# An image layer of attention and a frequency filter on eight cores: x folded before it is normalized, and three steps moved

## The chip, the cores and the metric

One Trainium2 chip, a program on all 8 of its cores; each core works on one image of the batch and the cores exchange nothing. The metric is the device time in microseconds (us) of the slowest core, as the median of several executions. The engines of a core are named PE (TensorE, matrix products), ACT (ScalarE), DVE (VectorE), POOL (GpSimd) and SP (SyncE, which here only issues DMAs). A queue's name ends in q: SPq is SP's own sequence of instructions.

## The reference

Cut to what is computed, for one image x of 768 channels by 32 x 32 points (N = 1024):

```python
def reference(x, w_qkv, b_qkv, w_proj, b_proj, w1, b1, w2, b2):
    x = x + attention(gn(x))      # 12 heads of 64, scale 64**-0.5, softmax over 1024 tokens,
                                  # qkv = t @ w_qkv + b_qkv ; out = o @ w_proj + b_proj
    x = x + fourier(gn(x))
    return x

def gn(v, G=32, eps=1e-5):        # 32 groups of 24 channels
    return (g - mean(g)) / sqrt(var(g) + eps)

def fourier(x):                   # 8 blocks of 96 channels
    xf = rfft2(x, norm='ortho')
    xr, xi = complex_mul(xf, w1) + b1
    mask = sqrt(xr*xr + xi*xi + 1e-08) > 0.01
    xr, xi = complex_mul((xr*mask, xi*mask), w2) + b2
    return irfft2(xr + i*xi, norm='ortho')
```

The second `gn` is the one that the change is about: its mean and standard deviation are those of x1 = x + attention, per group of 24 channels.

## The kernel before, in words

Every product is made of three: each operand is split into a high part (ACT copies it into the type fp32r) and a low part (DVE or POOL subtracts the high part from the original), and PE adds high x high, high x low and low x high. So each tile passes PE, ACT, DVE, PE. Inside a core four stages follow one another; the order of work inside each engine's queue is the program's, and semaphores tie the queues together.

*q/k/v stage* (`qkv_stage`, until about 182 us). x is normalized by the first `gn`; 48 items of 18 matmuls (L589, L592), in 9 chunks of the weight. The six row tiles of a chunk's weight are split by ACT and DVE while the chunk before it runs: `split_weights` is called once per chunk, at the chunk's second item. The first attention steps lie already between the last items (row maxima L191, L225). At its end SP issues `v_load` for two of the three slots of v.

*Attention* (`attend_stage`, to about 447). 12 heads of 8 steps c; in a step PE does scores (L237, L238) and weighted sums (L720 to L722), ACT the exponential (L248) and its high part (L256), DVE the low part (L265) and row maxima. SP loads q, k, v, shifts and denominators. Beside this the filter's weights w1, w2 are split for a block per head: ACT's `filter_high` (L752 to L756, five evictions) at step c == SIDE, POOL the low parts and the stores to the scratch w_scr.

*Projection* (`project_stage`, to 508.3). Twelve items s (channel tile m = s // 2, half h = s % 2) of 18 matmuls; for each, DVE adds bias and residual into x1 (L1027, wait for `p_mm_done`, count `p_add_done`) and takes statistics. PE writes items into a ring of five PSUM banks. ACT and POOL meanwhile split the projection weight (POOL L973) and the four tiles `df` of the forward transform's matrix ("D tiles": SP loads one of two staging slots, ACT copies L995, POOL subtracts L976, SP loads the next). After item 5 the group statistics of the first three channel tiles are made: `GroupStats` alternates small steps, `vector_1/3/5/7` on DVE, `tensor_2/4` on PE, `scalar_6` on ACT (a square root, with its table load L143). Then three tiles of x1 are normalized (L1040) and folded: `fold_step` (L865, L869, L872) takes sums and differences of the image's upper and lower half, then of its left and right half, six operations a tile, on DVE for two tiles and on POOL for one. PE transposes the folded x in eight tiles (L888) into the bank pair ps_t; ACT evicts each (L894), DVE takes the low part (L899), and the transpose two places later waits for that low part.

*Filter* (`filter_stage`, to the end). Two turns, k = 0, 1, of three channel tiles (four blocks j of 96 channels) each. The order of steps is written out by hand in `ORDER`: F forward transform (PE L1224, ACT eviction L1315, DVE low part L1399), A first weight (L1242, ACT L1326), M mask (L1407, L1409), H hidden (L1336, L1415), B second weight (L1260), I inverse transform (L1279), E its unfolding, T transposes of the next turn, G the `GroupStats` steps of the second three tiles, D the split of the inverse matrices (ACT L1360, POOL L1493), N the normalizing of the second three tiles (L1391, DVE), which POOL folds behind it. SP loads w1 (L1157) and w2 (L1167) of each block, the inverse matrices in one piece, and stores the output. A step's small letter is a step of the turn before.

## Time and profile before

| | |
|---|---|
| median of 3 runs | 639.42 us (638.25 to 642.67) |
| profiled execution | 638.07 us |
| its slowest core's span | 636.3 us (core 6) |
| spans of cores 0 to 7 | 631.8, 635.7, 632.7, 631.2, 634.1, 635.4, 636.3, 627.8 us |
| mean granted clock of cores 0 to 7 | 0.983, 0.977, 0.985, 0.987, 0.985, 0.983, 0.980, 0.989 |
| PE busy (page, core with a span of 635.4) | 604.8 us, 95% |
| DVE busy | 443.9 us, 70% |
| ACT busy | 385.0 us, 61% |
| POOL busy | 133.2 us, 21% |

The granted clock is the share of full speed (2.4 GHz) at which TensorE was allowed to run; its other level is half of that. The page is of one core, the rows below are of core 6, in microseconds from its own start. In a timeline row the first two numbers are start and length; a bracket gives the engine's idle time ahead of it and what ended that. A length of several equal instructions, x18 for instance, is of all of them together.

### The profile page before, as it was taken

Reading aid. Unit: us, or ns where it says so; the run is one execution under the profiler, and the core shown is the slowest. Engines: PE = TensorE matmul, PEld = TensorE weight load, DVE = VectorE, ACT = ScalarE, POOL = GpSimd, SP = SyncE. Lnnn points to the kernel's source line nnn. Section 1 sums busy time; section 2 is a strip of 40 time slices with the busy share of each in tenths; the row PEclk is TensorE's granted clock in tenths of the full one; section 3 lists DMA queues with packets and bytes.
Section 4 is the critical chain, followed back from the end, with each engine's and each line's share of the span. In section 5 each row is a group of like instructions: output and inputs, shape, how many; then the busy total and the mean of one; then the engine's idle time right before and its main releaser. Section 6 shows DMA issues by size and latency. Waiting matters only on the chain.

```text
span 635.4 us, 8823 instructions; the slowest of 8 cores (627.8 to 636.3 us)
## 1 busy us (share of the span) xinstructions
PE 604.8 (95%) x3179; PEld 500.5 (79%) x3179; DVE 443.9 (70%) x646; ACT 385.0 (61%) x634; POOL 133.2 (21%) x141
## 2 busy tenths in 40 slices
PE   5999999999989999999999999999989888899996
PEld 4889999787877777776777777777768687899985
DVE  4854323544257888887888888875777779786775
ACT  2554321323358998887889898899701245855761
POOL 3100000000030033112213202020546049324015
PEclk8899999999999999999999999999999898899999
DMA  8277989573365684486386367100160071032002
GB/s 233 71 227 227 260 180 246 186 215 114 121 171 146 148 176 125 86 179 144 65 190 161 71 145 163 40 17 18 47 213 27 1 205 30 16 104 86 1 2 99
DMA packets 62018, 78.74 MB, mean 124 GB/s; under 512 B 10100, under 2 KB 44788, under 8 KB 61848
## 3 DMA queue, kind: packets, MB, share of 16 engines
q1 hardware_dynamic: 60104, 72.76, 43.5%
q0 software_dynamic: 1872, 5.43, 3.3%
q8 instruction: 25, 0.41, 0.3%
q14 instruction: 17, 0.14, 0.1%
HBM read 51.83 MB, written 26.29 MB: 123 GB/s over the span
## 4 chain that ended last, share of the span: by engine, by line
PE 78%; DVE 8%; ACT 5%; issue 3%; POOL 2%; DMA 2%; POOLq 0%; SPq 0%; ACTq 0%; DVEq 0%
PE a_ps L589 14%; PE a_ps L592 8%; PE a_ps_m L191 6%; PE a_ps L237 6%; PE a_ps L722 6%; PE a_ps L721 6%; PE a_ps L720 6%; PE a_ps L238 6%; PE f_ps_b L1260 4%; PE f_ps_i L1279 4%; PE f_ps_f L1224 3%; PE f_ps_a L1242 3%; PE p_ps L1059 2%; POOL p_wl L973 2%; ACT x L248 1%
## 5 line engine op out<-in xcount | busy, mean ns | idle before, releaser
L225 DVE TENSOR_REDUCE a_mx<-a_ps_m 128x1 fp32r<-128x1024 f32 x96 | 117.1, 1220 | 34.4 <-PE a_ps_m L191 34.1
L265 DVE TENSOR_TENSOR a_pl<-x,xt 128x1024 fp32r<-128x1024 f32 x96 | 117.4, 1223 | 16.2 <-ACT xt L256 16.1
L248 ACT ACTIVATE x<-a_ps 128x1024 f32<-128x1024 f32 x96 | 97.9, 1020 | 28.8 <-PE a_ps L238 24.6
L256 ACT ACTIVATE xt<-x 128x1024 fp32r<-128x1024 f32 x96 | 101.7, 1059 | 2.8
L589 PE MATMUL a_ps<-vd,xt 128*128 128x512 f32 x288 | 87.3, 391 | 0.0
L237 PE MATMUL a_ps<-a_q,a_k 128*128 128x512 f32 x192 | 76.4, 398 | 3.2 <-ACT x L248 1.6
L720 PE MATMUL a_ps<-xt,vd 128*128 128x512 f32 x192 | 75.4, 393 | 0.5 <-ACT x L283 0.5
L722 PE MATMUL a_ps<-a_pl,vd 128*128 128x512 f32 x192 | 75.7, 394 | 0.0
L721 PE MATMUL a_ps<-xt,vd 128*64 128x512 f32 x192 | 75.5, 393 | 0.0
L238 PE MATMUL a_ps<-a_q,a_k 128*128 128x512 f32 x192 | 75.3, 392 | 0.0
L589 PEld LDWEIGHTS a_ps<-vd,xt 128*128 128x128 f32 x288 | 53.9, 188 | 11.8 <-issue 0.3
L191 PE MATMUL a_ps_m<-a_k,a_q 128*128 128x512 f32 x192 | 60.2, 395 | 1.3 <-DVE a_mx L225 1.3
L479 ACT ACTIVATE x<-a_ps,q_bias 128x512 fp32r<-128x512 f32 x24 | 16.3, 688 | 62.8 <-PE a_ps L589 62.8
L589 PE MATMUL a_ps<-rb,xt 128*128 128x512 f32 x144 | 54.1, 389 | 0.0
L592 PE MATMUL a_ps<-xt,vd 128*128 128x256 f32 x288 | 51.9, 283 | 0.0
L565 DVE SCALAR_TENSOR_TENSOR x<-a_ps,q_bias,x 128x512 fp32r<-128x512 f32 x24 | 17.8, 750 | 47.3 <-ACT x L479 47.3
L722 PEld LDWEIGHTS a_ps<-a_pl,vd 128*128 128x128 f32 x192 | 36.0, 188 | 18.3
L237 PEld LDWEIGHTS a_ps<-a_q,a_k 128*128 128x128 f32 x192 | 36.0, 188 | 11.8 <-issue 2.2
L592 PEld LDWEIGHTS a_ps<-xt,vd 128*128 128x128 f32 x288 | 45.0, 192 | 0.2
L191 PEld LDWEIGHTS a_ps_m<-a_k,a_q 128*128 128x128 f32 x192 | 35.2, 188 | 11.1 <-issue 2.5
L720 PEld LDWEIGHTS a_ps<-xt,vd 128*128 128x128 f32 x192 | 36.0, 188 | 9.6 <-issue 0.7
L238 PEld LDWEIGHTS a_ps<-a_q,a_k 128*128 128x128 f32 x192 | 36.1, 188 | 8.0
(170 smaller groups left out, 1062.9 us busy)
## 6 DMA issues: line engine op xcount, KB each, us to landing
qk_scr<-x SPq DMA_DIRECT2D x24, 512.0 KB, 3.6
a_q<-qk_scr SPq DMA_DIRECT2D x36, 256.0 KB, 6.6
a_k<-qk_scr SPq DMA_DIRECT2D x36, 256.0 KB, 7.6
wp<-in_L_conv_w_qkv SPq DMA_DIRECT2D x8, 768.0 KB, 7.8
v_scr<-x SPq DMA_DIRECT2D x24, 256.0 KB, 5.3
vd<-v_scr SPq DMA_DIRECT2D x12, 512.0 KB, 9.3
w_scr<-xt POOLq DMA_DIRECT2D x8, 509.2 KB, 6.8
rb<-rec_scr SPq DMA_DIRECT2D x12, 256.0 KB, 3.9
```

The source lines that it names most:

```text
L191: mm = pe.matmul(att.ps_m[:, h], att.q1[:, r, c * P:(c + 1) * P], att.k1[:, r, h], start=True, stop=True)
L225: dve.reduce_max(att.mx[:, r, c:c + 1], att.ps_m[:, :], axis=AX.X).then_inc(att.max_read, 1)
L237: pe.matmul(att.ps_s[:, s % RS, h], att.k1[:, r, c * P:(c + 1) * P], att.q1[:, r, h], start=True, stop=False)
L238: mm = pe.matmul(att.ps_s[:, s % RS, h], att.k2[:, r, c * P:(c + 1) * P], att.q2[:, r, h], start=False, stop=True)
L248: act.activation(att.prob[:, s % RP, :], att.ps_s[:, s % RS, :], ACT.Exp, scale=1 / math.sqrt(D)).then_inc(att.exp_done, 1)
L256: act.activation(att.ph[:, s % RP, :], att.prob[:, s % RP, :], ACT.Copy).then_inc(att.hi_done, 1)
L265: dve.tensor_tensor(att.pl[:, w, :], att.prob[:, w, :], f(att.ph[:, w, :]), ALU.subtract).then_inc(att.lo_done, 1)
L589: mm = pe.matmul(ps[:, r, :], ww[:, w, t, m * P:(m + 1) * P], xx[:, t, a, :], start=first, stop=last)
L592: mm = pe.matmul(ps[:, r, 0:CW], xx[:, t, h, n:n + P], ww[:, w, t, :], start=first, stop=last)
L720: pe.matmul(ps_o[:, h], vo, ph[:, w, h], start=(c == 0), stop=False)
L721: pe.matmul(ps_o[0:D, h], vl, ph[:, w, h], start=False, stop=False)
L722: pe.matmul(ps_o[:, h], vo, pl[:, w, h], start=False, stop=(c == NT - 1)).then_inc(pv_done, 1)
```

## The change

Three steps are moved ahead of the filter. The weight splits of a chunk are spread over three items, two row tiles at each, beginning at the chunk's first item. The two `v_load` calls go from the end of the q/k/v stage's SP block into the attention's SP block, behind its waits for the last stores and ahead of `shift_load`. SIDE goes from 5 to 0.

The second `gn` is taken apart. x1 is folded as it is (`fold_halves`, in place of `fold_step`, into slots of `quarter`): of the first turn tile 0 on POOL after its adds, tiles 1 and 2 on DVE after items 3 and 5; of the second turn all three on POOL, in the projection's POOL block. The mean is subtracted as four times the mean from the quarter that holds the sum of all four (`four_means`, `centre`). The reciprocal standard deviation is stored to a scratch rs_scr and loaded back as 96 channels by 8 blocks (`respread_rstd`), and it is the scale of ACT's eviction and DVE's low part in step F, which wait for it. The D tiles' low parts on POOL come behind the wait for the adds of the fourth channel tile. The transposes take the tiles in the order `T_TILES` and lie spread over items 8 to 11. The group statistics are spread over items 5 to 8 and over a longer part of the filter's first turn; N is gone, G8 is new. The inverse matrices come in three loads (`load_inverse`).

The diff, cut to its core (other lines rename buffers: x1's folded parts have storage of their own for the second turn, `o_raw` and x's high and low parts are lists of tiles):

```diff
-            sp.wait_ge(mm_done, ITEMS)
-            for r in range(1, HB):
-                v_load(sp, att, v_scr, r, r)
...
-            def split_weights(ci):
+            def split_weights(ci, ts=range(CT)):
...
-                for t in range(CT):
+                for t in ts:
                     split_weight(ci, t)
...
-                if s == starts[ci] + 1 and 1 <= ci < len(CHUNKS) - 1:
-                    split_weights(ci + 1)
+                if s - starts[ci] < QT and 1 <= ci < len(CHUNKS) - 1:
+                    split_weights(ci + 1, range(2 * (s - starts[ci]), 2 * (s - starts[ci]) + 2))
...
-    SIDE = 5
+    SIDE = 0
...
             for q in att.stored:
                 sp.wait_ge(q, STORED)
+            for r in range(1, HB):
+                v_load(sp, att, v_scr, r, r)
             shift_load(sp, att, 1)
...
+def fold_halves(eng, flt, k, t, temps, last=None):
+
+    ch = k * QT + t
+    done = flt.fold_done[ch]
...
+    lo, hi = flt.x1[:, ch, 0:HALF], flt.x1[:, ch, HALF:N]
+    ops = (ALU.add, ALU.subtract)
+
+    def halves(n):
+        eng.tensor_tensor(temps[n % len(temps)], lo, hi, ops[n]).then_inc(done, 1)
+
+    def quarters(n):
+        v = row(temps[n % len(temps)])
+        for m, op in enumerate(ops):
+            eng.tensor_tensor(out(flt.quarter(k, t, 2 * n + m)), v[:, :, 0, :], v[:, :, 1, :], op).then_inc(done, 1)
+
+    if last is not None:
+        eng.wait_ge(flt.fold_done[last], FOLDS)
+    halves(0)
+    if len(temps) == 2:
+        halves(1)
+        eng.wait_ge(done, 2)
+        quarters(0)
+        quarters(1)
+    else:
+        eng.wait_ge(done, 1)
...
+        quarters(0)
+        eng.wait_ge(done, 3)
+        halves(1)
+        eng.wait_ge(done, 4)
+        quarters(1)
+
+
+def centre(dve, flt, k):
+
+    if k == 0:
+        dve.wait_ge(flt.m4_done, 1)
+    for t in range(QT):
+        ch = k * QT + t
+        dve.wait_ge(flt.fold_done[ch], FOLDS)
+        q = flt.quarter(k, t, 0)
+        dve.tensor_scalar(q, q, flt.m4[:, ch:ch + 1], None, ALU.subtract).then_inc(flt.centred, 1)
+
+
+def four_means(dve, flt, k, ready):
+
+    dve.wait_ge(ready, 4)
+    ts = slice(k * QT, (k + 1) * QT)
+    dve.tensor_scalar(flt.m4[:, ts], flt.mean[:, ts], 4.0, None, ALU.mult).then_inc(flt.m4_done, 1)
+    dve.wait_ge(flt.m4_done, k + 1)
+
+
+def respread_rstd(sp, flt, rs_scr, k, ready):
+
+    sp.wait_ge(ready, GroupStats.DONE)
+    cs = slice(k * QC, (k + 1) * QC)
+    sp.dma_start(rs_scr[cs].rearrange("(t p) -> p t", p=P), flt.rstd[:, k * QT:(k + 1) * QT], allow_slow_non_contiguous=True).then_inc(flt.rs_stored, 16)
+    sp.wait_ge(flt.rs_stored, 16 * (k + 1))
+    sp.dma_start(flt.rs[:, k * QB:(k + 1) * QB], rs_scr[cs].rearrange("(j b) -> b j", b=BS), allow_slow_non_contiguous=True).then_inc(flt.rs_loaded, 16)
...
 FOLDS = 6
+T_TILES = (2, 3, 4, 5, 6, 7, 0, 1)
...
+    quarter, part = divmod(T_TILES[n], 2)
     if n == 0:
         for t in range(QT):
-            pe.wait_ge(flt.fold_done[t], FOLDS * (k + 1))
+            pe.wait_ge(flt.fold_done[k * QT + t], FOLDS)
+    if T_TILES[n] == 0:
+        pe.wait_ge(flt.centred, QT * (k + 1))
...
-        TURNED = {(ITEMS - 2, 3): (0,), (ITEMS - 2, 4): (1,), (ITEMS - 1, 0): (2,), (ITEMS - 1, 1): (3,), (ITEMS - 1, 2): (4,),
-                  (ITEMS - 1, 3): (5, 6), (ITEMS - 1, 4): (7,)}
+        TURNED = {(8, 0): 0, (8, 3): 1, (9, 0): 2, (9, 3): 3, (10, 0): 4, (10, 2): 5, (10, 4): 6, (11, 0): 7}
...
             for n, (t, h) in enumerate(PIECES):
                 pool.wait_ge(wh_done, EARLY + n + 1)
                 pool.tensor_tensor(wl[:, t, cols[h]], wp[:, t, cols[h]], f(wh[:, t, cols[h]]), ALU.subtract).then_inc(wl_done, 1)
-            for n, (p, t) in enumerate(D_TILES):
-                pool.wait_ge(d_hi, n + 1)
-                pool.tensor_tensor(df[:, 1, p, t, :], stage(n), f(df[:, 0, p, t, :]), ALU.subtract).then_inc(d_lo, 1)
-            pool.wait_ge(norm_done, 1)
-            fold_step(pool, xs, ev, QT - 1, flt.fold_done[QT - 1], 0)
+            pool.wait_ge(wl_done, EARLY + len(PIECES))
+            for k, t in ((0, 0), (1, 0), (1, 1), (1, 2)):
+                pool.wait_ge(add_done, 2 * (k * QT + t) + 2)
+                if (k, t) == (1, 0):
+                    for n, (p, d) in enumerate(D_TILES):
+                        pool.wait_ge(d_hi, n + 1)
+                        pool.tensor_tensor(df[:, 1, p, d, :], stage(n), f(df[:, 0, p, d, :]), ALU.subtract).then_inc(d_lo, 1)
+                    pool.wait_ge(ol_done, 2 * CT)
+                fold_halves(pool, flt, k, t, flt.pool_temp, {QT: 0, QT + 1: QT, QT + 2: QT + 1}.get(k * QT + t))
...
                 if s == G0 - 1:
                     channel_stats(dve, mem, flt, range(QT))
                     group.vector_1(dve)
+                if s in (3, 5):
+                    dve.wait_ge(wl_done, EARLY + len(PIECES))
+                    fold_halves(dve, flt, 0, m, flt.dve_temp, m - 1 if m == 2 else None)
+                if s == G0:
                     group.vector_3(dve)
+                    four_means(dve, flt, 0, group.dve_ready)
+                if s == G0 + 1:
                     group.vector_5(dve)
+                    centre(dve, flt, 0)
+                if s == G0 + 2:
                     group.vector_7(dve)
-                    dve.wait_ge(group.dve_ready, group.DONE)
-                    dve.wait_ge(wl_done, EARLY + len(PIECES))
-                    for n, t in enumerate((QT - 1, *range(QT - 1))):
-                        dve.tensor_scalar(xs[:, t, :], x1[:, t, :], mean[:, t:t + 1], rstd[:, t:t + 1],
-                                          ALU.subtract, ALU.mult).then_inc(norm_done, 1)
-                        if n:
-                            dve.wait_ge(norm_done, n + 1)
-                            fold_step(dve, xs, ev, t, flt.fold_done[t], 0)
-                if s == ITEMS - 2:
-                    for n in range(2, NT):
-                        turned_low(dve, flt, ps_t, 0, n)
...
                 for t in range(CT):
-                    if (s, t) == (G0, QT):
+                    if (s, t) == (G0, CT - 1):
                         group.tensor_2(pe)
-                    if (s, t) == (G0 + 1, 2):
+                    if (s, t) == (G0 + 1, CT - 1):
                         group.tensor_4(pe)
...
+                    if (s, t) in TURNED:
+                        turn_tile(pe, flt, ident, ps_t, 0, TURNED[s, t])
...
         ORDER = [(w[0], int(w[1]), int(w[3])) for w in """
-            G1.0 F0.0 F0.1 G2.0 i2.0 G3.0 F0.2 F0.3 e2.0 i2.1 e2.1 A0.0 G4.0 G5.0 G6.0 F1.0 G7.0 F1.1 N0.0 A0.1 M0.0
-            F1.2 A0.2 F1.3 N0.1 H0.0 A0.3 M0.1 A1.0 F2.0 F2.1 H0.1 A1.1 N0.2 A1.2 F2.2 F2.3 B0.0 A1.3 M1.0 B0.1
-            B0.2 H1.0 M1.1 F3.0 A2.0 B0.3 B0.4 H1.1 A2.1 F3.1 M2.0 A2.2 A2.3 B1.0 B1.1 M2.1 F3.2 B1.2 H2.0 F3.3 B1.3 A3.0
-            B1.4 D0.0 H2.1 A3.1 T0.0 D0.1 T0.1 A3.2 B2.0 D0.2 A3.3 M3.0 B2.1 T0.2 T0.3 B2.2 M3.1 I0.0 H3.0 B2.3 B2.4 H3.1 I0.1 E0.0 B3.0
+            F0.0 F0.1 i2.0 F0.2 F0.3 e2.0 i2.1 e2.1 A0.0 F1.0 G1.0 F1.1 A0.1 G2.0 M0.0
+            F1.2 A0.2 G3.0 F1.3 H0.0 A0.3 G4.0 M0.1 A1.0 G5.0 F2.0 F2.1 G6.0 H0.1 A1.1 G7.0 A1.2 F2.2 F2.3 B0.0 A1.3 M1.0 B0.1
+            B0.2 H1.0 M1.1 G8.0 F3.0 A2.0 B0.3 B0.4 H1.1 A2.1 F3.1 M2.0 A2.2 A2.3 B1.0 B1.1 M2.1 D0.0 F3.2 B1.2 H2.0 F3.3 B1.3 A3.0
+            B1.4 D0.1 H2.1 A3.1 T0.0 T0.1 A3.2 B2.0 D0.2 A3.3 M3.0 B2.1 T0.2 T0.3 B2.2 M3.1 I0.0 H3.0 B2.3 B2.4 H3.1 I0.1 E0.0 B3.0
             T0.4 B3.1 T0.5 E0.1 B3.2 T0.6 I1.0 T0.7 E1.0 B3.3 B3.4 I1.1 E1.1
             """.split()]
...
+            def load_inverse(n):
+                if n >= 2:
+                    sp.wait_ge(c_lo, n - 1)
+                sp.dma_start(raw[:, n % 2, :, :], di_in[:, 3 * n:3 * n + 3, :]).then_inc(c_loaded[n % 2], 16)
...
             load_w1(0, 0)
             load_w1(0, 1)
             load_w2(0, 0)
+            respread_rstd(sp, flt, rs_scr, 0, flt.first_ready)
             sp.wait_ge(flt.p_mm_done, PROJECT_ITEMS)
             sp.wait_ge(flt.d_lo, 2 * QTILES)
...
             load_w2(0, QB - 1)
-            sp.dma_start(raw, di_in).then_inc(c_loaded, 16)
+            for n in range(2):
+                load_inverse(n)
+            respread_rstd(sp, flt, rs_scr, 1, group.dve_ready)
...
                     for j in range(QB):
                         load_w1(k + 1, j)
+                        if j == 1:
+                            load_inverse(2)
...
                     act.wait_ge(a_mm, after(k, FI, 4 * (j - 2) + 3))
+                    act.wait_ge(flt.rs_loaded, 16 * (k + 1))
                 act.activation(xf[:, j % 2, 0, 2 * par:2 * par + 2, at:at + cols],
-                               ps_f[0:BS, i % 2, 0:2 * cols].rearrange("p (r n) -> p r n", r=2), ACT.Copy).then_inc(f_hi, 1)
+                               ps_f[0:BS, i % 2, 0:2 * cols].rearrange("p (r n) -> p r n", r=2), ACT.Copy,
+                               scale=flt.rs[:, k * QB + j:k * QB + j + 1]).then_inc(f_hi, 1)
 
             def biased(k, j, n):
...
+                if n == 0:
+                    dve.wait_ge(flt.rs_loaded, 16 * (k + 1))
                 dve.wait_ge(f_hi, after(k, FI, i))
-                dve.tensor_tensor(xf[:, j % 2, 1, 2 * par:2 * par + 2, at:at + cols],
-                                  ps_f[0:BS, i % 2, 0:2 * cols].rearrange("p (r n) -> p r n", r=2),
-                                  f(xf[:, j % 2, 0, 2 * par:2 * par + 2, at:at + cols]), ALU.subtract).then_inc(f_lo, 1)
+                dve.scalar_tensor_tensor(xf[:, j % 2, 1, 2 * par:2 * par + 2, at:at + cols],
+                                         ps_f[0:BS, i % 2, 0:2 * cols].rearrange("p (r n) -> p r n", r=2),
+                                         flt.rs[:, k * QB + j:k * QB + j + 1],
+                                         f(xf[:, j % 2, 0, 2 * par:2 * par + 2, at:at + cols]), ALU.mult, ALU.subtract).then_inc(f_lo, 1)
 
             def masked(k, j, par):
...
-                if what == "N" and k + 1 < TURNS:
-                    norm(k + 1, n)
...
+                    if j == 8:
+                        four_means(dve, flt, 1, group.dve_ready)
+                        centre(dve, flt, 1)
...
             pool.wait_ge(flt.p_mm_done, PROJECT_ITEMS)
+            pool.wait_ge(flt.fold_done[CT - 1], FOLDS)
...
-                for t in range(QT if k + 1 < TURNS else 0):
-                    pool.wait_ge(norm_done, k * QT + t + 1)
-                    fold_step(pool, xs, ev, t, fold_done[t], FOLDS * (k + 1))
```

## Rows read from the trace of the kernel before

**Rows 1.** Span and mean granted clock by core; the two that end last.

```profile
core 1: 635.7 us, clock 0.977
...
core 6: 636.3 us, clock 0.980
```

**Rows 2.** Four stretches, core 6: length; PE, PEld, DVE, ACT, POOL busy; PEclk, DMA, GB/s.

```profile
465.30:508.30 43.00, 39.59 (x182) 31.79 (x182) 30.78 (x55) 8.06 (x14) 12.50 (x10) 0.96 0.15 53
...
512.12:522.34 10.22, 9.26 (x76) 9.01 (x75) 7.06 (x17) 4.96 (x12) 3.67 (x3) 1.00 0.84 224
522.34:558.45 36.11, 31.06 (x205) 30.02 (x205) 29.25 (x51) 24.34 (x59) 23.07 (x19) 0.83 0.15 41
...
587.83:612.03 24.20, 23.68 (x194) 22.92 (x194) 18.13 (x43) 19.28 (x50) 0.00 (x0) 1.00 0.01 2
```

**Rows 3.** Instructions of two DVE lines: ns least/median/most, when, shapes.

```profile
L1409 DVE SCALAR_TENSOR_TENSOR f_hf<-f_sq,f_hf x16: 720/722/1701, 520.2 to 614.6; 96x544 f32<-96x544 f32 x16
...
L865 DVE TENSOR_TENSOR wp<-wp x2: 691/1178/1665, 484.2 to 491.9; 128x512 f32<-128x512 f32 x2
```

**Rows 4.** PE timeline in the q/k/v stage: start, length, work, [idle before <- releaser].

```profile
120.74 0.70 PE L191 MATMUL a_ps_m<-a_k,a_q 128*128 128x512 f32 x2 [0.63 <-DVE a_mx L225]
```

**Rows 5.** Chain that ended last: one item of 18 matmuls.

```profile
130.54 4.08 PE a_ps L589 x18
```

**Rows 6.** Timeline of all engines at the start of attention.

```profile
182.94 1.59 SPq L270 DMA_DIRECT2D vd<-v_scr  x2
...
188.24 1.02 ACT L248 ACTIVATE x<-a_ps 128x1024 f32<-128x1024 f32 x1 [4.17 <-DMA qk_scr<-x]
...
189.31 0.50 PE L237 MATMUL a_ps<-a_q,a_k 128*128 128x512 f32 x1 [1.89 <-ACT x L248]
```

**Rows 7.** Timeline inside attention.

```profile
209.70 1.03 ACT L248 ACTIVATE x<-a_ps 128x1024 f32<-128x1024 f32 x1
...
212.61 0.39 PE L237 MATMUL a_ps<-a_q,a_k 128*128 128x512 f32 x1
...
287.76 0.67 SPq L216 DMA_DIRECT2D a_q<-x  x1
...
288.78 0.35 ACT L752 ACTIVATE xt<-x 96x192 fp32r<-96x192 f32 x1
...
289.63 0.47 PE L237 MATMUL a_ps<-a_q,a_k 128*128 128x512 f32 x1 [1.06 <-issue]
```

**Rows 8.** Timeline inside the projection.

```profile
470.28 2.68 POOL L976 TENSOR_TENSOR vd<-p_staged,vd 128x544 fp32r<-128x544 f32 x2 [5.04 <-ACT vd L995]
...
473.83 0.75 DVE L1027 SCALAR_TENSOR_TENSOR x<-p_ps,bp,x 128x512 f32<-128x512 f32 x1 [2.60 <-PE p_ps L1059]
...
476.03 0.66 ACT L995 ACTIVATE vd<-p_staged 128x544 fp32r<-128x544 f32 x1 [0.94 <-DMA p_staged<-in_df]
...
476.70 1.28 ACT L143 ACT_TABLE_LOAD   x1
...
496.11 0.49 ACT L894 ACTIVATE xt<-p_ps_t 128x384 fp32r<-128x384 f32 x1 [13.68 <-PE p_ps_t L888]
```

**Rows 9.** PE timeline at the transposes of the projection.

```profile
500.83 0.55 PE L888 MATMUL p_ps_t<-ident,wp 128*128 128x128 f32 x3 [2.33 <-DVE xt L899]
```

**Rows 10.** The stretch behind it, columns as in rows 2.

```profile
501.50:505.00 3.50, 3.50 (x13) 2.82 (x12) 2.11 (x4) 0.90 (x2) 0.00 (x0) 0.51 0.00 0
```

**Rows 11.** Waits of SP's queue: line <- releaser: total us, times, longest.

```profile
SPq L1157 <- ACTq L1301: 34.6, 1, 34.6
```

**Rows 12.** Timeline of SP: start, length of the issuing.

```profile
196.53 4.15 SPq L679 DMA_DIRECT2D bv<-in_L_conv_b_qkv  x1
...
510.51 1.23 SPq L1167 DMA_DIRECT2D f_w<-w_scr  x2
```

**Rows 13.** DMA issues: count, KB each, median us to landing.

```profile
den_t<-den_scr SPq DMA_DIRECT2D x12, 4.0 KB, 1.6
...
rec_scr<-rec_t SPq DMA_DIRECT2D x12, 4.0 KB, 1.4
```

## What the change should do to the time

> **What bounds the kernel now.** First the cores: core 6 ends last [rows 1], and every time below is from its trace. Then the stretches: TensorE (PE) is busy nearly everywhere, at the 2.4 GHz level; the exception is the first turn of the filter, from its second block (F2.0) to the first inverse transform (I0.0): 36.11 us at a mean granted clock of 0.83 with VectorE (DVE) busy for 29.25, where the same steps of the second turn take 24.20 at 1.00 [rows 2]. The reason is in the durations: L1409 takes 0.72 us as a rule and up to 1.70, and L865 on DVE 0.69 or 1.67; the long ones lie where GpSimd (POOL) folds x [rows 3]. So DVE is slowed there, PE waits, and its clock falls. Elsewhere PE's timeline is read for its few idle notes.
>
> **The change, part by part.** *Three moves ahead of the filter.* (1) Weight splits: six at once delay a row maximum, and PE idles 0.63 us at 120.74 [rows 4], once more alike at 156.71. Two per item fit beside an item of 4.08 [rows 5]. The loads that they read are issued a chunk earlier, so starting one item sooner waits for nothing. Gain 1.3. (2) The two v loads are issued at 182.94, right after the last store, and ScalarE (ACT) waits 4.17 for that store to land before it may overwrite the slot; PE idles 1.89 [rows 6]. Behind the stores they no longer compete with them; PE needs them only eight steps on, and the shift load that they are now queued ahead of waits on SP for rows that come later anyway. Gain 0 (the store is slow by itself) to 1.9; I take 1.9, as ACT needs to come only 1.9 earlier of 4.17. (3) The filter weights' evictions move from step 5 to step 0 of a head. PE idles 1.06 at 289.63 because the shift row was issued only at 287.76, behind head loads [rows 7]; an earlier weight block leaves those loads alone. Against it: ACT has an exp ready at 210.73 that PE uses at 212.61, a cover of 1.88; five evictions, the first 0.35 and none much longer [rows 7], take at most 1.8 of it, and what they exceeded would be lost in each of eight heads. Gain 0 to 1.1, taken as 1.1. Sum 4.3 on core 6; core 1 (635.7 [rows 1]) shows no idle of kind (3), so whichever is then last gains about **-4.0**, bounds -2.5 to -5.
>
> *Folding early.* Normalizing goes, and x1 is folded raw: tile 0 on POOL, tiles 1 and 2 on DVE between the adds, the second turn's three on POOL. A DVE fold is about four operations of the size of L865, 2.8 us alone and up to 6.7 beside POOL [rows 3]; it delays adds by up to 5, hidden by the five PSUM banks, and makes PE wait about 1.0 in all for the two group averages, about as now. What is late next is new. POOL does the low parts of the four transform tiles (D tiles) now behind the wait for add 8. From PE's 465.3: four items of 4.08, two averages (1.5), 1.0 of waits and 0.2 of start bring item 7's end to 484.3; add 0.75, so 485.1 [rows 5, 8]. POOL's first two low parts take 2.68 together. SP can only then load the next tile; ACT started on the fourth tile 3.07 after the second low part ended (472.96 to 476.03) [rows 8]. So: 487.8, 490.8; its copy and the table load behind it 0.66 and 1.28, 492.8; the square root, about 0.2; and only then, in ACT's order, the eviction of the first transposed tile, 0.49, and DVE's low part, about the same: 494.1 [rows 8]. PE reaches the third transposed tile, which waits for that low part, at 484.3 + 4.1 + 0.7 (two tiles) + 0.7 = 489.7. A **new stall of 4.4 us**. Now such a wait is 2.33 [rows 9], followed by 3.5 us at the 1.2 GHz level (0.51), a loss of 1.7 [rows 10]; I count one such fall again. The stage: eight items 32.7, transposes and averages about 4, waits 1.0, stall 4.4, clock 1.7: 43.8 against 43.0 [rows 2]: **+0.8** (-0.9 without the fall, +2.5 with two).
>
> *The scale at the eviction.* The per-channel rstd is stored and loaded back as [96, 8]; ACT and DVE wait for it at the first forward eviction. SP issues this behind w1 and w2 loads, whose waits are released only when ACT, then PE, enter the filter: SP waits 34.6 us there now [rows 11]. So it can't start early. Call B the end of PE's projection. w2's two issues take 1.23 [rows 12]. The store and the load: nearest rows 1.4 (rec_scr) and 1.6 (den_t) [rows 13]; above, the element-wise bv load held SP for 4.15 [rows 12], so with landing 1.4 to 5.6 and 1.6 to 5.8. I stay near the small ones, somewhat above as there are 384 elements behind the w2 load: 2.5 and 1.9. With eviction and low part (1.0) the third forward product starts at B + 6.6; now it is 512.12 against B = 508.30, or 3.8 [rows 2]. **+2.8** (+1.5 to +11). PE's idle of about 5 us should cost clock as after the 2.33 [rows 9, 10]: one fall or two, **+2.0** (0 to +3.4). The Trainium skill ("DMA: Bandwidth & Descriptors", section "Anatomy of one DMA") puts the fixed cost of a DMA at about 2.0 us; by it the pair would be 4.0, an estimate, and the sum 0.4 smaller. The small rows of this trace, 1.4 and 1.6, lie under it.
>
> A scale pointer lengthens 32 ACT evictions by perhaps 0.1 each: ACT has room in the second turn (19.28 busy of 24.20 [rows 2]), 0 to +0.5. The load of the last third of the inverse matrices waits for POOL's first low part; DVE's and ACT's D steps come earlier to cover it; if not, 0.5.
>
> *The filter's first turn.* From the third forward product to F2.0 now 10.22; with the idle of the contended DVE gone about 9.6: **-0.6**. F2.0 to I0.0: the second turn's 24.20, four transposed tiles (1.3), and about 2.9 of the waits that aren't the folds' (ACT is busy 24.34 of 36.11 now, and PE idles behind it): 28.4 against 36.11 [rows 2]: **-7.7** (-10.6 to -4). The rest of the kernel is the same. POOL's three folds for the second turn (some 7 us each, from its 3.67 and 23.07 busy in the two stretches where they lie now) follow the D tiles and the adds, so until about 518; there DVE waits for the scale or reads PSUM and one SBUF operand.
>
> Sum: -4.0 + 0.8 + 2.8 + 2.0 - 0.6 - 7.7 + 0.2 = -6.5. The profiled execution took 638.07 (span 636.3, 1.8 around it): 631.6. It lies 1.35 under the median of three, 639.42, from which I forecast **632.9**. A difference of 1% (6.4 us) is about what a measurement of this kernel tells from none.
>
> **Rivals.** *A, the relief is whole and the clock stays up*: F2.0 to I0.0 takes 25.5, no fall after the new stalls, the scale back in B + 5.2: -2.9 - 3.7 - 1.4 more, so 625. For it: the second turn does run so [rows 2]. Against: a wait of 2.33 was enough for a fall [rows 9, 10]. *B, ACT takes DVE's place* in the first turn: its 24.34 plus 0.8 for pointers are as long as PE's 25.5, so each of its waits shows; 32 instead of 28.4: 636.5. For it: ACT's 24.34 [rows 2]; against: it waits less when DVE is quick. *C, slower: the scale's round trip*: if store and load each hold SP as bv did, 4.15 beside their landing [rows 12, 13], the chain is 5.6 + 5.8 + 1.2 + 1.0 = 13.6 behind B instead of 6.6, 7.0 more, and PE falls to 1.2 GHz for one more stretch, 1.7: 641.6. It decides from a chain longer than B + 13. For it: elements of 4 bytes, as there; against: bv stood behind the load of w_proj. *D, it doesn't do what it says*: if the stalls at tile three and at the scale each grew into the relief, nothing but the moves would be left, 635.4; this lies between forecast and B.
>
> **How the numbers follow.** Forecast (629 to 636.5, D included) 0.5, A 0.2, B 0.2, C 0.1. The range leaves out half of A's far side and a little beyond C: 624 to 642. Faster by over 1% (under 633): half of the forecast, and A: 0.45. Slower by over 1% (above 645.8) only past C: 0.07. The rest within 1%: 0.48.
>
> **What the profile after would show.** PE's idles at 120.74, 156.71, 189.31 and 289.63 gone; POOL's D parts behind add 8, ACT's copy of the fourth tile some 15 us later than now, and PE's idle of some 4 us at the third transposed tile, put down to DVE's low part; PE's idle of some 5 us in the first forward block, ACT waiting for the rs load; L1409 at 0.72 throughout the first turn; F2.0 to I0.0 below 30 us. The prediction is wrong if either new stall is missing or twice as long, or if that stretch stays above 32.

## The result, and the profile after

The change made the kernel slower: 665.17 us median (663.15 to 666.40, 4 runs) against 639.02, a ratio of 1.0379 (95% interval 1.0340 to 1.0419). The forecast was 632.9 in a range of 624 to 642. In some executions, whatever the kernel, the cores of a die run at a lower clock and the time is some per cent longer; ratios, and the times of the experiments below (medians), are of the executions without that. By cores, columns span and clock, where [rows 1] had 635.7 and 636.3:

```profile
core 2: 663.2 us, clock 0.956
...
core 5: 663.5 us, clock 0.951
```

Core 5 ends last and is shown here. The table is worked out from the starts of PE's instructions in the traces: for each core the length of a stretch, then the median of the eight. F0.0 is the first forward product, F0.2 the third of that block, F2.0 the first of the third block, I0.0 the first inverse product; "q/k/v" starts with its first product of 18, "attention" with its first weighted sum, and the second turn runs to the core's end. The last four columns are kernels of the experiments below.

| stretch, us | before | after | no_trip | direct_first | best | best_order |
|---|---|---|---|---|---|---|
| q/k/v, up to attention | 164.3 | 162.7 | 162.8 | 162.5 | 162.7 | 162.6 |
| attention | 262.2 | 262.1 | 263.0 | 262.1 | 262.4 | 262.0 |
| projection, to F0.0 | 61.5 | 62.7 | 62.8 | 62.6 | 56.9 | 57.3 |
| F0.0 to F0.2 | 3.2 | 22.1 | 2.6 | 2.6 | 2.6 | 2.6 |
| F0.2 to F2.0 | 10.2 | 12.7 | 11.0 | 11.0 | 11.0 | 11.0 |
| F2.0 to I0.0 | 35.7 | 33.1 | 28.8 | 28.9 | 30.3 | 27.4 |
| I0.0 to the second turn | 15.1 | 21.2 | 14.7 | 14.9 | 15.0 | 17.0 |
| the second turn | 62.7 | 62.8 | 62.8 | 62.8 | 62.8 | 62.8 |

Before and after differ most in F0.0 to F0.2: 19 us, some three quarters of the loss. The stretches of core 5 with their engines, columns as in [rows 2]; the lines are projection, F0.0 to F0.2, to F2.0, to I0.0, to the second turn:

```profile
462.30:509.55 47.25, 41.50 (x188) 33.60 (x187) 30.13 (x59) 7.94 (x14) 25.00 (x24) 0.93 0.22 69
509.55:530.99 21.44, 1.67 (x14) 1.44 (x12) 2.02 (x4) 0.86 (x2) 7.36 (x8) 0.65 0.36 47
530.99:544.16 13.17, 12.75 (x81) 12.41 (x82) 6.59 (x23) 6.60 (x13) 0.00 (x0) 0.79 0.43 125
544.16:576.07 31.91, 26.71 (x207) 25.51 (x205) 22.35 (x52) 23.60 (x58) 5.97 (x3) 0.92 0.16 34
576.07:600.67 24.60, 24.60 (x115) 22.98 (x115) 13.39 (x33) 7.80 (x24) 5.35 (x3) 0.55 0.26 72
```

In the second line hardly any engine works: 1.67 of 21.44 on PE, 0.86 on ACT, 2.02 on DVE, and on POOL, the busiest, 7.36. In the last one PE is busy throughout, and slow: a clock of 0.55, that is the 1.2 GHz level for most of it. PE's timeline names the wait in the first forward block, and three more; the one at the transposes was 2.33 in [rows 9]:

```profile
492.93 0.90 PE L939 MATMUL p_ps_t<-ident,wp 128*128 128x128 f32 x3 [4.49 <-DVE xt L950]
...
530.99 3.03 PE L1285 MATMUL f_ps_f<-vd,xt 128*96 128x288 f32 x12 [19.77 <-DVE f_xf L1456]
...
568.72 0.89 PE L1321 MATMUL f_ps_b<-f_w,f_hh 97*128 97x192 f32 x6 [2.24 <-issue]
...
576.07 4.13 PE L1340 MATMUL f_ps_i<-f_di,f_y 128*128 128x256 f32 x15 [2.42 <-DVE f_y L1483]
```

What the 19.77 is shows in the chain that ended last (the first fence below, the first turn's trip). SP's timeline has the second turn's trip and the load that it holds up (the second fence):

```profile
510.26 15.36 DMA rs_scr<-rstd
...
525.64 4.06 DMA rs<-rs_scr
```

```profile
547.85 0.38 SPq L920 DMA_DIRECT2D rs_scr<-rstd  x1
564.54 0.34 SPq L922 DMA_DIRECT2D rs<-rs_scr  x1
...
569.10 0.42 SPq L1223 DMA_DIRECT2D f_late<-in_di  x1
```

The store of 384 reciprocal deviations, 1.5 KB, took 15.4 us to land, its load 4.1. In the second turn SP stood 16.7 us at the same wait, and only then issued, behind the first two weight loads of the next turn, the last third of the inverse matrices (569.10). ACT waited for it, and its eviction that PE needs for I0.0 came that much later, so PE waited too. By the waits (total, times, longest):

```profile
ACT f_xf L1377 <- DMA rs<-rs_scr: 23.0, 1, 23.0
...
POOL vd L1030 <- DVE x L1081: 12.5, 1, 12.5
...
ACT f_di L1423 <- DMA f_late<-in_di: 3.3, 1, 3.3
```

The second of these lines is POOL's wait for the eighth add, in front of the D tiles. The relief of the first turn came too: L1409 of before, up to 1701 ns in [rows 3], is L1467 now; beside it L1473, of which more below:

```profile
L1467 DVE SCALAR_TENSOR_TENSOR f_hf<-f_sq,f_hf x16: 720/720/722, 539.9 to 641.8; 96x544 f32<-96x544 f32 x16
...
L1473 DVE TENSOR_TENSOR f_hh<-f_hf,f_hh x16: 709/721/1884, 543.0 to 643.7; 96x544 fp32r<-96x544 f32 x16
```

### The profile page after: what moved, and what is told of

It reads as the page before. It is cut to its first block, busy times and chain, and to the rows that moved or that the text cites. A ratio compares the mean times of both kernels' runs of the same rounds, so it can differ in the third digit from the quotient of the medians.

```text
span 663.5 us, 8862 instructions; the slowest of 8 cores (649.4 to 663.5 us)
## 1 busy us (share of the span) xinstructions
PE 615.7 (93%) x3179; PEld 510.0 (77%) x3179; DVE 435.1 (66%) x648; ACT 388.5 (59%) x634; POOL 119.5 (18%) x141
## 4 chain that ended last, share of the span: by engine, by line
PE 74%; ACT 8%; DMA 6%; issue 5%; DVE 3%; POOL 2%; SPq 1%; POOLq 0%; another core or an unknown queue 0%; ACTq 0%; DVEq 0%
PE a_ps L591 15%; PE a_ps L594 8%; PE a_ps_m L193 5%; PE a_ps L239 5%; PE a_ps L240 5%; PE a_ps L726 5%; PE a_ps L725 5%; PE a_ps L724 5%; PE f_ps_i L1340 4%; PE f_ps_b L1321 4%; PE p_ps L1110 4%; PE f_ps_f L1285 3%; PE f_ps_a L1303 3%; DMA rs_scr<-rstd 2%; ACT x L250 2%
## 5 line engine op out<-in xcount | busy, mean ns | idle before, releaser
L591 PE MATMUL a_ps<-vd,xt 128*128 128x512 f32 x216 | 66.3, 396 | 0.0
L1285 PE MATMUL f_ps_f<-vd,xt 128*96 128x288 f32 (+1 forms) x192 | 29.7, 302 | 19.8 <-DVE f_xf L1456 19.8
L591 PEld LDWEIGHTS a_ps<-vd,xt 128*128 128x128 f32 x216 | 40.9, 191 | 9.1 <-issue 0.3
L239 PEld LDWEIGHTS a_ps<-a_q,a_k 128*128 128x128 f32 x192 | 36.0, 188 | 10.2 <-issue 1.5
L724 PEld LDWEIGHTS a_ps<-xt,vd 128*128 128x128 f32 x192 | 36.0, 188 | 9.6 <-issue 0.7
L1285 PEld LDWEIGHTS f_ps_f<-vd,xt 128*96 128x96 f32 x192 | 26.6, 173 | 20.1 <-DVE f_xf L1456 20.0
```

Source lines behind the costliest of these rows:

```text
L239: pe.matmul(att.ps_s[:, s % RS, h], att.k1[:, r, c * P:(c + 1) * P], att.q1[:, r, h], start=True, stop=False)
L591: mm = pe.matmul(ps[:, r, :], ww[:, w, t, m * P:(m + 1) * P], xx[t][a], start=first, stop=last)
L724: pe.matmul(ps_o[:, h], vo, ph[:, w, h], start=(c == 0), stop=False)
L1285: mm = pe.matmul(ps_f[0:BS, i % 2, 0:cols], xt[:, a, n * QTILES + t, j * BS:(j + 1) * BS], df[:, c, par, t, at:at + cols], start=(q == 0), ...
```

## The experiments

Kernels are edits of the changed one unless it says otherwise. Ratios are to the kernel before, run on the same chip.

**no_trip: the loads of a constant in place of both trips.**

```diff
+            for k in range(TURNS):
+                sp.dma_start(flt.rs[:, k * QB:(k + 1) * QB], di_in[0:BS, 0, k * QB:(k + 1) * QB]).then_inc(flt.rs_loaded, 16)
+                sp.wait_ge(flt.rs_loaded, 16 * (k + 1))
             load_w1(0, 0)
...
-            respread_rstd(sp, flt, rs_scr, 0, flt.first_ready)
...
-            respread_rstd(sp, flt, rs_scr, 1, group.dve_ready)
```

> This kernel leaves the scale's round trip out: the scale comes from a constant loaded before the filter starts, so its values are not the reciprocal standard deviations; every instruction that uses it stays. Theory 1 (the round trip through memory is the whole loss, once as PE's idle of 21 us in the first forward block and once as SP held for the second turn's trip while the last third of the inverse matrices waits): F0.0 to F0.2 falls from 22.1 to about 4, F0.2 to F2.0 from 12.7 to about 10.2, F2.0 to I0.0 from 33 to about 29, I0.0 to the second turn from 21.2 to 15.1, together about 635 instead of 665. Theory 2 (the raw fold itself or the new order of steps is slow, on POOL, DVE or ACT): only the 18 us in the first forward block go, 645 or more, and the two later stretches stay at 33 and 21.

Every instruction that uses the scale stays; its values are a constant and not the reciprocal deviations. 637.41 us, ratio 0.9943 (0.9908 to 0.9978). Core 1, stretches F0.0 to F0.2, to F2.0, to I0.0, to the second turn:

```profile
507.80:510.40 2.60, 1.67 (x14) 1.44 (x12) 2.02 (x4) 0.97 (x2) 1.50 (x2) 1.00 0.77 200
510.40:521.40 11.00, 10.26 (x81) 9.91 (x82) 6.91 (x23) 6.60 (x13) 5.92 (x7) 1.00 0.70 194
521.40:550.20 28.80, 25.33 (x206) 24.21 (x205) 22.80 (x53) 24.01 (x60) 6.53 (x3) 1.00 0.16 43
550.20:564.90 14.70, 14.68 (x115) 13.63 (x115) 12.79 (x32) 7.07 (x21) 5.08 (x3) 1.00 0.38 109
```

All four stretches came within 1.5 us of theory 1, and theory 2 falls: fold and order of steps are not slow. Seven cores end between 622.4 and 629.3; the eighth, 636.1, spent 22.3 us from I0.0 to the second turn at a clock of 0.62.

**second_split: the second turn's store stays, SP's wait for it and the load come behind the inverse matrices.**

```diff
-            respread_rstd(sp, flt, rs_scr, 1, group.dve_ready)
+            respread_rstd(sp, flt, rs_scr, 1, group.dve_ready, (0,))
...
                             load_inverse(2)
+                            respread_rstd(sp, flt, rs_scr, 1, group.dve_ready, (1,))
```

> Only the second turn's trip is changed: its store is issued where it was, but SP waits for it behind the load of the last third of the inverse matrices. Theory 1: that load is issued some 5 us earlier, ACT's and POOL's last split of the inverse matrices too, PE's idles before I0.0 shrink and the half clock behind them goes: F2.0 to I0.0 about 30 instead of 33, I0.0 to the second turn 15 to 17 instead of 21, in all 655 to 658. Theory 2: nothing moves, 665, since PE waits for something else before I0.0.

660.21, ratio 1.0316 (1.0248 to 1.0384); F2.0 to I0.0 31.7, I0.0 to the second turn 17.9. That is 5 us of the 7 to 10 that theory 1 gave to this wait: PE's 2.2 us at L1321 stayed, and on four cores of eight the stretch from I0.0 on still ran at a mean clock of 0.60 to 0.67.

**no_gate: POOL's D tiles ahead of the wait for the eighth add.**

```diff
-                pool.wait_ge(add_done, 2 * (k * QT + t) + 2)
                 if (k, t) == (1, 0):
                     for n, (p, d) in enumerate(D_TILES):
...
                     pool.wait_ge(ol_done, 2 * CT)
+                pool.wait_ge(add_done, 2 * (k * QT + t) + 2)
```

> Only POOL's four low parts of the transform's matrix come ahead of the wait for the eighth add. Theory 1 (the stall of 4.5 us at the third transposed tile is the chain POOL, SP, ACT, DVE that starts behind this wait, and the half clock behind it is its consequence): the stall goes, P8 to F0.0 falls from 26.2 to about 20.5, and as the store of the scale starts when ACT and PE enter the filter, the whole gain stays: 659. Rival: the gain is swallowed by the scale's chain, which starts no earlier, 664 to 665.

660.02, ratio 1.0313 (1.0241 to 1.0385). The stall at the third tile is gone on all cores, but the projection takes 60.3, not 57: now POOL's parts lie beside a fold and the statistics of DVE, and PE waits for the first group average, 1.3 to 2.9 us by core, 2.78 on core 0:

```profile
466.18 4.19 DVE L878 TENSOR_TENSOR wp<-wp 128x256 f32<-128x256 f32 x4
...
473.42 1.22 DVE L110 TENSOR_SCALAR p_parts<-mv 128x3 fp32r<-128x3 f32 x1
```

The four operations of L878 took 1.86 on core 0 of the changed kernel (3.50 on core 5), L110 0.17 on both, and there the profile shows no wait of PE for this average on any core. Neither theory had this: the gate keeps POOL away from DVE's folds, and pays for it with the stall.

**moves: the kernel before with the three moves alone** (weight splits spread, `v_load` moved, SIDE 0, as in the diff ahead).

> The kernel before with only the three moves ahead of the filter. As forecast: about 4.0 us less than before, 635. Rival: on most cores only the weight splits and the two v loads show, some 1.9 us by the median of the stretch up to attention, and nothing in attention: 637.2.

637.58, ratio 0.9948 (0.9914 to 0.9981), that is -3.3 us (-1.2 to -5.5): it does not tell the two apart. The stretches speak for the rival: q/k/v 163.0 instead of 164.3, attention 262.1 as before. The idles of [rows 4] are gone on all cores. That of [rows 7] is gone too (0.08 is left on core 6), but now eight heads lose a little where the row maxima are turned. PE's timeline on core 6 of the kernel before, and then of moves, the last weighted sum of a step and what follows it:

```profile
237.59 0.39 PE L722 MATMUL a_ps<-a_pl,vd 128*128 128x512 f32 x1
237.91 0.23 PE L199 MATMUL a_ps_m<-identr,a_mx 128*8 128x128 f32 x1
...
239.42 0.39 PE L722 MATMUL a_ps<-a_pl,vd 128*128 128x512 f32 x1
239.65 0.63 PE L191 MATMUL a_ps_m<-a_k,a_q 128*128 128x512 f32 x2
```

```profile
235.32 0.39 PE L721 MATMUL a_ps<-a_pl,vd 128*128 128x512 f32 x1
235.82 0.23 PE L199 MATMUL a_ps_m<-identr,a_mx 128*8 128x128 f32 x1
...
237.31 0.40 PE L721 MATMUL a_ps<-a_pl,vd 128*128 128x512 f32 x1
237.76 0.70 PE L191 MATMUL a_ps_m<-a_k,a_q 128*128 128x512 f32 x2
```

From start to start 0.32 became 0.50, and 0.23 became 0.45. Over attention the eleven intervals of the first kind on this core sum to 5.05 us instead of 4.10, the fifty of the second to 12.61 instead of 11.72: 1.8 us lost, more than the 1.06 of [rows 7] that went. The intervals of the first kind grew in eight heads and in no other, as many as split a weight block, so SIDE is the likely cause; a run with SIDE alone was not made.

**packed: 128 runs of 12 bytes to the scratch, and back in six pieces** (RS_PIECES: the runs in which the four blocks of 96 channels lie in three tiles of 128)**.**

```diff
+    rows = rs_scr[k * QC:(k + 1) * QC].rearrange("(p t) -> p t", t=QT)
+    sp.dma_start(rows, flt.rstd[:, k * QT:(k + 1) * QT]).then_inc(flt.rs_stored, 16)
...
+    for j, b, t, p, n in RS_PIECES:
+        sp.dma_start(flt.rs[b:b + n, k * QB + j:k * QB + j + 1], rows[p:p + n, t:t + 1], allow_slow_non_contiguous=True).then_inc(flt.rs_loaded, 16)
```

> Only the layout of the scratch is changed: each partition stores its three values as one run of 12 bytes, 128 runs instead of 384 elements of 4 bytes, and the load back takes the same 384 elements in six pieces. Theory 1a (the store is slow by its number of small elements): the store lands in about 3 us instead of 9 to 17, the load in 4 to 12 as before, F0.0 to F0.2 falls from 22.1 to 10 to 16, in all some 655. Theory 1b (a write of less than some size to memory is slow, whatever its number, or the trip waits for other cores): the store stays at 8 us or more and the time at 663 to 667.

**direct: six copies from partition to partition, no scratch.**

```diff
+    for j, b, t, p, n in RS_PIECES:
+        sp.dma_start(flt.rs[b:b + n, k * QB + j:k * QB + j + 1], flt.rstd[p:p + n, k * QT + t:k * QT + t + 1]).then_inc(flt.rs_loaded, 16)
```

> The scratch in memory is left out: six copies from partition to partition, 384 elements of 4 bytes in all, take the values from rstd to rs, in both turns. Theory 1a (small elements cost, wherever they go): one trip instead of two, some 6 to 10 us to landing, F0.0 to F0.2 about 12 to 15, in all 650 to 655, with the second turn's hold of SP gone too. Theory 1b (small writes to memory cost): the copies land in 2 to 3 us, F0.0 to F0.2 about 7 to 8, in all 640 to 643.

**spaced and spaced64: the change's trip, each element 512 or 64 bytes from the next.**

```diff
+SPACE = 128
...
-    sp.dma_start(rs_scr[cs].rearrange("(t p) -> p t", p=P), flt.rstd[:, k * QT:(k + 1) * QT], allow_slow_non_contiguous=True).then_inc(flt.rs_stored, 16)
+    sp.dma_start(rs_scr[cs, 0:1].rearrange("(t p) s -> p (t s)", p=P), flt.rstd[:, k * QT:(k + 1) * QT], allow_slow_non_contiguous=True).then_inc(flt.rs_stored, 16)
```

> The trip as in the change, 384 elements of 4 bytes each way, but in the scratch each element lies 512 bytes from the next. Theory 1c (writes of 4 bytes to neighbouring addresses hold each other up in memory): the store lands in 2 to 4 us, and F0.0 to F0.2 falls from 22 to about 9 to 12, time 650 or less. Theory 1a' (the cost is per small write to memory, wherever it lands): nothing changes, store 9 to 17, time 663 to 667, or more if the spread reads are slower.

> The trip as in the change with each element 64 bytes from the next in the scratch (4 in the change, 512 in the kernel with wide spacing, where store and load landed in 3.0 and 1.9 us). If neighbours must share a piece of memory smaller than 64 bytes to hold each other up, the store lands in about 3 us as at 512; if the piece is larger, it stays between 3 and 9 or more. The time is 640 in the first case, 645 to 665 in the second.

These four belong together. The DMA issues of core 6 (count, KB each, median us to landing over both turns) in the changed kernel, packed, direct, spaced and spaced64, in this order; of the twelve pieces of packed and direct the four of 96 elements are shown, the others lie within 0.3 of them:

```profile
rs_scr<-rstd SPq DMA_DIRECT2D x2, 1.5 KB, 13.8
rs<-rs_scr SPq DMA_DIRECT2D x2, 1.5 KB, 3.9
```

```profile
rs<-rs_scr SPq DMA_DIRECT2D x4, 0.4 KB, 3.9
...
rs_scr<-rstd SPq DMA_DIRECT2D x2, 1.5 KB, 3.4
```

```profile
rs<-rstd SPq DMA_DIRECT2D x4, 0.4 KB, 1.8
```

```profile
rs_scr<-rstd SPq DMA_DIRECT2D x2, 1.5 KB, 2.4
rs<-rs_scr SPq DMA_DIRECT2D x2, 1.5 KB, 1.9
```

```profile
rs_scr<-rstd SPq DMA_DIRECT2D x2, 1.5 KB, 2.8
rs<-rs_scr SPq DMA_DIRECT2D x2, 1.5 KB, 1.8
```

| | changed | packed | direct | spaced | spaced64 |
|---|---|---|---|---|---|
| F0.0 to F0.2, us | 22.1 | 12.1 | 7.0 | 7.1 | 6.8 |
| time, us | 665.17 | 648.40 | 637.56 | 640.35 | 641.15 (one run) |
| ratio (interval) | 1.0379 (1.0340 to 1.0419) | 1.0122 (1.0077 to 1.0167) | 0.9972 (0.9926 to 1.0018) | 1.0013 (0.9973 to 1.0052) | |

It is not the number of elements (spaced has the same 384, each way) and not memory as such (spaced goes there and back in 5): it is elements of 4 bytes that lie side by side. 64 bytes of distance were as good as 512. Lying side by side is not enough by itself: rec_scr of [rows 13] is 128 writes of 32 bytes, one behind the other, and lands in 1.4; the 128 of 12 bytes in packed took 2.3 to 6.6. Whether the load back is slow by its own neighbours or by the writes before it was not separated; with 64 bytes between the elements both are gone.

Nor is it other traffic of the core, or the sending. In the second turn of core 1 all the store's packets lie within 1.26 us of its issue, and from there to the landing (8.0 us) the core moves nothing; in spaced they lie as early, and the landing is at 1.7. The changed kernel, to 1.26 us and from there on, then spaced to 1.28:

```profile
DMA packets 400, 0.00 MB, mean 1 GB/s; under 512 B 400, under 2 KB 400, under 8 KB 400
...
rs_scr<-rstd SPq DMA_DIRECT2D x1, 1.5 KB, 8.0
```

```profile
DMA packets 0, 0.00 MB, mean 0 GB/s; under 512 B 0, under 2 KB 0, under 8 KB 0
```

```profile
DMA packets 400, 0.00 MB, mean 1 GB/s; under 512 B 400, under 2 KB 400, under 8 KB 400
...
rs_scr<-rstd SPq DMA_DIRECT2D x1, 1.5 KB, 1.7
```

**early: SP does the first trip ahead of the weights' loads; second wait as in second_split; the D tiles behind the seventh add.**

```diff
                 if (k, t) == (1, 0):
+                    pool.wait_ge(add_done, 2 * QT + 1)
...
+            respread_rstd(sp, flt, rs_scr, 0, flt.first_ready)
             load_w1(0, 0)
```

> The program's order alone: SP does the first turn's trip ahead of the loads of the weights, the second turn's wait comes behind the inverse matrices, and POOL's low parts of the transform's matrix wait for the seventh add instead of the eighth. Theory 1 (each trip takes some 20 us and is harmless once it starts early): the scale is there some 20 us behind the square root, about 508 to 510, F0.0 to F0.2 falls from 22.1 to 7 or less; P8 to F0.0 falls by 4 to 6 and P0 to P8 stays; with the second turn's relief about 640. Theory 2 (the trip is slow because of what runs at that place): F0.0 to F0.2 stays above 12.

648.78, ratio 1.0114 (1.0063 to 1.0165). The projection fell to 57.1, so of the three places tried the seventh add is the right gate. The trip began at 488 to 493, and ACT's first eviction was at 512.2 to 514.1 on every core: 21 to 25 us, still behind PE, which now came at 500 to 505. F0.0 to F0.2 is 13.0: theory 1's 7 and 640 missed, since the trip is longer and the need earlier than it reckoned with. The number is theory 2's, above 12, but not its reason: at another place in the queue the trip was no quicker.

**direct_first and best: the copies of direct ahead of the weights' loads; in best also the gate at the seventh add.**

> The copies from partition to partition, now issued ahead of the weights' loads in SP's queue. Theory 1 (what was left of PE's idle in the first forward block, 5.4 us, is SP's place for the copies): the scale is there long before PE comes, F0.0 to F0.2 falls from 7.0 to about 3.5, the half clock behind it goes too and F0.2 to F2.0 from 12.9 to about 10.5; 634 to 635 instead of 640. Rival: ACT comes to the first forward eviction late for another reason (its own order), F0.0 to F0.2 stays above 5, 638 to 640.

> The same with POOL's low parts of the transform's matrix behind the seventh add instead of the eighth, which in the kernel with the early trip took the stage from P0 to F0.0 from 62.7 to 57.2. If both hold together, 629, some 1.8% below the kernel before. Rival: without the stall at the third transposed tile PE reaches the filter before the copies, the weights or ACT are there, and 2 to 4 us of it come back in F0.0 to F0.2: 631 to 633.

direct_first 631.81, ratio 0.9913 (0.9875 to 0.9951); best 631.83, ratio 0.9902 (0.9868 to 0.9936). In both F0.0 to F0.2 is 2.6, so what best's rival expected there did not come, nor did the 629. best gains 5.7 in the projection by the median, and yet its time is that of direct_first, since the slowest core lost it again; core 6 of best from F2.0 to I0.0, then to the second turn:

```profile
514.50:545.20 30.70, 28.15 (x206) 27.22 (x205) 22.97 (x53) 23.96 (x57) 6.52 (x3) 0.89 0.17 44
545.20:567.60 22.40, 22.40 (x116) 20.88 (x115) 12.77 (x32) 7.77 (x23) 5.03 (x3) 0.61 0.21 67
```

**best_order: best with one step of the written order later.**

```diff
-            B1.4 D0.1 H2.1 A3.1 T0.0 T0.1 A3.2
+            B1.4 H2.1 A3.1 D0.1 T0.0 T0.1 A3.2
```

> The kernel with the copies first and the gate at the seventh add, and one step of the written order moved: D0.1 comes behind H2.1 and A3.1. In every kernel with the change so far DVE's low part of H2.1 takes 1.9 us instead of 0.7 beside POOL's low part of D0.1, PE waits 2.15 us for it, and on one or two cores of eight the clock falls behind it for the whole stretch from I0.0 to the second turn (22 instead of 14.7 us), which sets the slowest core. If that reading is right, PE's wait shrinks to below 1 us, F2.0 to I0.0 falls from 30.3 to 28 or 29, the fall is gone on most cores, and the slowest core comes down by 4 to 8 us: 624 to 627. Rival: POOL's part slows another DVE operation that PE waits for instead, and the fall stays: 630 to 632.

629.06, ratio 0.9824 (0.9787 to 0.9862), the fastest of all by the slowest core, though not by the cores' median of the profiled execution (604.7 from the first product on, best 603.9). L1483 is L1473 of the changed kernel, here on core 7; below it F2.0 to I0.0 and to the second turn, on core 2 and then on core 7:

```profile
L1483 DVE TENSOR_TENSOR f_hh<-f_hf,f_hh x16: 709/722/723, 514.4 to 606.9; 96x544 fp32r<-96x544 f32 x16
```

```profile
511.00:538.40 27.40, 25.41 (x207) 24.27 (x205) 21.73 (x50) 23.27 (x58) 6.00 (x3) 1.00 0.16 41
538.40:553.10 14.70, 14.70 (x114) 13.59 (x115) 13.88 (x35) 7.54 (x24) 5.04 (x3) 1.00 0.40 116
```

```profile
515.60:542.90 27.30, 25.37 (x205) 24.19 (x203) 21.60 (x50) 23.22 (x58) 6.01 (x3) 1.00 0.16 41
542.90:563.90 21.00, 20.95 (x115) 19.74 (x116) 14.30 (x35) 7.75 (x24) 5.07 (x3) 0.67 0.29 82
```

DVE's 1.9 us are gone and PE's wait for them too, but PE now waits 1.36 in front of I0.0 for POOL's last D part (it ends at 538.27 on core 2, I0.0 starts at 538.37), and behind it the clock falls on four cores of eight. The reading had the contention right and the clock wrong; the rival had the fall right, but PE waits for POOL itself and not for another operation of DVE.

## Why the prediction was wrong

**The step that failed is the scale at the eviction**, twice. Its first term, store 2.5 and load 1.9, was mis-sized: 8 to 20 and 4 to 12.5, so the third forward product came at B + 22 instead of B + 6.6. The two small rows of [rows 13] move runs of 32 bytes, not of 4; in form the nearest row was bv's, elements of 4 bytes, and of it the prediction took the time that SP was held, 4.15 [rows 12]. Its landing, 12.9 on core 6, stands in the trace of before as well, but behind the load of w_proj (2304 KB, 13.1), so that trace does not tell what dense elements cost. Rival C, the slow trip, was the right mechanism, but stopped at B + 13.6 for the same reason; the term's upper bound, written as +11, is +9.8 by the same figures. no_trip shows that the trip is the loss, spaced that it comes from small elements lying side by side. With the elements apart the term holds: F0.0 to F0.2 is 7.1 in spaced, about B + 7, where the forecast had B + 6.6.

The Trainium skill ("DMA: Bandwidth & Descriptors", section "Why small descriptors are slow (HBM only)") says that copies from SBUF to SBUF don't pay for small descriptors as those to HBM do; direct agrees, with 1.8 against 13.8. But spaced stores elements as small to memory in 2.4, so a small descriptor is not by itself what cost here. The 2.0 us that the prediction takes from the Trainium skill ("DMA: Bandwidth & Descriptors", section "Anatomy of one DMA") are stated there for DMAs issued through GpSimd. These are SP's; direct's copies, 1.7 to 2.7, lie near it all the same.

Its second term was not priced: of the second turn's trip the prediction counted no wait of SP, though the last third of the inverse matrices is issued behind it; "if not, 0.5" became 16.7 us of SP, PE's wait before I0.0 and, by the cores' median, 6.1 of slow clock. second_split returned a part, direct all of it (29.0 and 14.8 in the two stretches). Both of the prediction's own signs of being wrong came: a stall of 19.77 where it had some 5, and F2.0 to I0.0 at 33.1, above 32.

The other terms, as far as the runs separate them:

- *Three moves, -4.0*: -3.3 (-1.2 to -5.5) on the slowest core. The splits gave the 1.3. In front of the scores of [rows 6] PE had waited 0.3 to 1.9 on six cores; with the moved v loads it no longer does on four of them, and still does on core 3 (0.73, as before) and core 6 (0.83). SIDE gave nothing in sum. The prediction named the price ("what they exceeded would be lost in each of eight heads") and took it at nothing.
- *Projection, +0.8*: 61.5 to 62.7, about +1.1. The stall at the third transposed tile, forecast as 4.4, is 4.49, with one fall behind it.
- *Clock behind the scale, +2.0*: +1.7 in F0.2 to F2.0 (12.7 against 11.0 without the trip).
- *F0.2 to F2.0 otherwise, -0.6*: +0.8 without the trip (11.0 against 10.2); missed, and small.
- *Pointers, +0.2*: the evictions went from 0.385 to 0.476 (median, core 6), the 0.1 that was reckoned; the second turn from 62.7 to 62.8.
- *F2.0 to I0.0, -7.7*: -6.9 without the trip, and L1467 at 0.72 throughout. Rival B, ACT in DVE's place at 32, is out.

Without the trip's two terms the forecast's sum is -11.3; no_trip gave -7.0 by the cores' median (615.3 to 608.3 from the first product on), but only -3.7 by the slowest core, because one core of eight ran I0.0 to the second turn at a clock of 0.62. So the trip is the larger part of the miss, but not all of it: with it near its forecast price (spaced) the kernel is as fast as the one before (1.0013), not 1% faster.

## What to carry to other kernels

Values of 4 bytes that change their layout through memory one by one cost here by how densely they lay, not by their bytes: give each its own 64 bytes, or copy from partition to partition, and read a DMA's price from its landing, not from its issue, and from a row whose runs are as short. A queue that waits for such a trip holds every load behind it, so put the wait behind what is needed sooner. And when a delay is removed from all cores, look at the slowest one: the time follows the core on which the clock falls.

## What was not expected of the hardware

- In the changed kernel 384 stores of 4 bytes side by side took 8.0 to 19.9 us, the reads behind them 3.7 to 12.5; with 64 bytes between them 2.8 to 3.5 and 1.7 to 1.9 in the first turn. On most cores a fast store was followed by a slow load and a slow store by a fast one; in early the scale was there within 2 us of the same time on all eight, each counted from its own start. Whether the cores hold each other up in memory was not tried.
- The same wait of PE, 1.36 us, stands on all eight cores of best_order; on core 2 the clock stayed at 1.00 behind it, on core 7 it fell to a mean of 0.67 for 21 us. What decides this is open.
- A DVE operation of two SBUF operands takes 0.72 alone and 1.88 beside a POOL operation (L1473). That agrees with the Trainium skill ("SBUF — State Buffer", section "Who interferes with whom"), by which a DVE instruction with two SBUF inputs contends with a GpSimd instruction that reads SBUF. In no_gate POOL's parts beside DVE's fold (L878, 4.19 against 1.86) moved PE's wait from one place to another.
